# Transposed weights from the host, expert weights loaded during the attention, and query and key parts stored once

**Profiler page.** One profiled execution on the slowest core, in us unless ns is written; L12 is line 12 of the kernel. 1 busy time (PEld: TensorE's weight loads), 2 busy tenths in 40 slices (PEclk: granted clock), 3 DMA queues, 4 the chain that ended last, 5 costly groups with the idle time before them and its releaser, 6 DMA issues. The chain is left out here.

```text
span 1134.4 us, 17313 instructions
## 1 busy us (share of the span) xinstructions
PE 914.0 (81%) x6075; PEld 448.9 (40%) x6075; DVE 710.2 (63%) x1350; ACT 631.1 (56%) x904; POOL 251.5 (22%) x1008
## 2 busy tenths in 40 slices
PE   3654548888788897887888888888789599999998
PEld 2430113434344444444444444444344344444443
DVE  5637778687786876878868688687610234353514
ACT  1532537777787777777877777777676221212110
POOL 3310323133331333323313233132330000000000
PEclk9875558899998989899998899999999599999999
DMA  6640111102111022021210211101100000000000
GB/s 185 201 154 21 42 43 38 59 22 69 61 30 59 29 63 68 23 64 33 64 59 22 69 38 54 59 23 59 54 17 27 0 1 0 10 1 9 1 9 10
DMA packets 38443, 52.50 MB, mean 46 GB/s; under 512 B 4521, under 2 KB 20018, under 8 KB 38322
## 3 DMA queue, kind: packets, MB, share of 16 engines
q1 hardware_dynamic: 38322, 51.07, 14.4%
HBM read 33.56 MB, written 10.49 MB: 39 GB/s over the span
## 5 line engine op out<-in xcount | busy, mean ns | idle before, releaser
L710 DVE TENSOR_SCALAR_CACHE_REDUCE Sc<-ps,thrlow 128x1024 f32<-128x1024 f32 x256 | 327.8, 1281 | 137.5 <-PE ps L846 95.7
L557 ACT ACTIVATE E<-ps 128x1024 f32<-128x1024 f32 x256 | 260.1, 1020 | 162.3 <-PE ps L739 160.3
L846 PE MATMUL ps<-KA,QA 72*128 72x512 bf16 x512 | 178.3, 435 | 139.4 <-DVE Sc L710 134.0
L735 PE MATMUL ps<-QB,KB 127*128 127x512 bf16 x512 | 209.0, 408 | 6.1 <-ACT E L557 3.7
L739 PE MATMUL ps<-away,MK 128*128 128x128 fp8e4 x2048 | 211.6, 228 | 0.0
L739 PEld LDWEIGHTS ps<-away,MK 128*128 128x128 fp8e4 x2048 | 169.1, 103 | 100.3 <-issue 22.2
L546 ACT ACTIVATE MK<-Sc,maskb 128x1024 fp8e4<-128x1024 f32 x144 | 164.3, 1141 | 51.1 <-DVE Sc L710 51.1
L754 PE MATMUL ps<-E,V 128*32 128x512 f32 x1024 | 151.1, 665 | 0.1
L609 DVE TENSOR_SCALAR_CACHE_REDUCE MK<-Sc,thrc 128x1024 fp8e4<-128x1024 f32 x112 | 142.9, 1276 | 0.0
L846 PEld LDWEIGHTS ps<-KA,QA 72*128 72x128 bf16 x512 | 32.9, 104 | 258.2 <-DVE Sc L710 188.0
L1153 PE MATMUL ps<-xe,wT 128*128 128x512 f32 x256 | 120.1, 614 | 0.1
(11 more groups left out here) (204 smaller groups left out, 975.8 us busy)
## 6 DMA issues: line engine op xcount, KB each, us to landing
qk_aug<-qkT SPq DMA_DIRECT2D x24, 384.0 KB, 4.2
QA<-qk_aug SPq DMA_DIRECT2D x32, 144.0 KB
KA<-qk_aug SPq DMA_DIRECT2D x32, 144.0 KB
KS<-qk_aug SPq DMA_DIRECT2D x32, 144.0 KB
QS<-qk_aug SPq DMA_DIRECT2D x32, 144.0 KB
QB<-qk_aug SPq DMA_DIRECT2D x32, 144.0 KB
KB<-qk_aug SPq DMA_DIRECT2D x32, 144.0 KB
KB<-MC SPq DMA_DIRECT2D x32, 104.0 KB
```

Of the source, the lines that this page charges most:

```text
L557: act.activation(T.E[:, g % 4, :], T.pWs[g % 2], ACT.Exp).then_inc(e_ready, 1)
L710: dve.tensor_scalar(T.Sc[:, n % 4, :], T.pA[:, :], T.thrlow[:, 0:1], None, ALU.max, ALU.max, accum_out=T.M[:, i % 3, n:n + 1]).then_inc(a_ ...
L735: nc.tensor.matmul(T.pWs[g % 2][:, c * 512:(c + 1) * 512], T.KB[0:BROWS, e, t * P:(t + 1) * P], T.QB[0:BROWS, e, c * 512:(c + 1) * 512], s ...
L846: last = nc.tensor.matmul(T.pA[:, c * 512:(c + 1) * 512], T.QA[0:KROWS, ea, ta * P:(ta + 1) * P], T.KA[0:KROWS, ea, c * 512:(c + 1) * 512] ...
```

**Old kernel.**

- time, median of 3 runs: 1140.77 us (1140.02 to 1149.47)
- profiled execution, its own time: 1136.08 us
- span of the profile: 1134.4 us
- busy PE, DVE, ACT, POOL: 914.0 (81%), 710.2 (63%), 631.1 (56%), 251.5 us (22%)
- `prepare`, from the start to the attention's first load: 73.02 us
- attention, to the feed-forward's first instruction on its chain of waits: 73.02 to 881.84 us
- feed-forward: from 881.84 us to the end
- HBM read, written: 33.56 MB, 10.49 MB

**Task.**

```python
def attention(x, Wq, Wk, Wv, Wo, bo, adaptive_threshold):
    q = (x @ Wq.T).reshape(B, S, H, D).transpose(0, 2, 1, 3)      # B=2 S=1024 H=16 D=8
    k = (x @ Wk.T).reshape(B, S, H, D).transpose(0, 2, 1, 3)
    v = (x @ Wv.T).reshape(B, S, H, D).transpose(0, 2, 1, 3)
    scores = jnp.einsum('bhqd,bhkd->bhqk', q, k) / jnp.sqrt(D)
    kth = jax.lax.top_k(scores, S // 2)[0][..., -1:]
    keep = (scores >= kth) & (scores >= jnp.clip(adaptive_threshold, 0.0, 1.0))
    attn = softmax(jnp.where(keep, scores, -jnp.inf))
    return jnp.einsum('bhqk,bhkd->bhqd', attn, v).transpose(0, 2, 1, 3).reshape(B, S, H * D) @ Wo.T + bo

def ffn(x_, up, gate, down, router, w_up_s, w_gate_s, w_down_s):    # 8 experts, hidden size 256
    onehot = one_hot(jnp.argmax(x_ @ router.T, axis=-1))
    h = silu(jnp.einsum('bc,ehc->ebh', x_, gate)) * jnp.einsum('bc,ehc->ebh', x_, up)
    y = jnp.einsum('ebc,be->bc', jnp.einsum('ebh,ech->ebc', h, down), onehot)
    return y + silu(x_ @ w_gate_s.T) * (x_ @ w_up_s.T) @ w_down_s.T

h = layernorm(x) * (1 + ca) + sa
x = x + ga * attention(h, ...)
h = layernorm(x) * (1 + cb) + sb
x = x + gb * ffn(h, ...)
```

**Modification.** The host concatenates all weights, transposed, into one array with 128 rows, so that the transposes by TensorE and the copies out go away. The four attention weights come in one transfer at the start; the other 54 tiles and the router are loaded by the attention's queue behind the first pair's loads, straight to their place. Query parts are stored once (3 rows of parts), key parts as the five rows 0, 1, 2, 0, 1; the attention's loads read the query rows three times by a broadcast and the key rows as three overlapping groups of three. The pairs of parts that meet are the same nine, in another order.

```diff
+KEYS = (0, 1, 2, 0, 1)
+STORES = (PARTS, len(KEYS))
@@ prepare, SP queue
-            for n, w in enumerate((wq, wk, wv, wo)):
-                sp.dma_start(nat[:, n, :], w).then_inc(att_loads, 16)
+            sp.dma_start(T.wT[:, 0:4 * C], weights_t[:, 0:4 * C]).then_inc(att_loads, 16)
             sp.dma_start(T.x[:, CT:, :], x[CHUNK:, :].rearrange("(t p) c -> p t c", p=P)).then_inc(x_loaded[1], 16)
-            n = 4
-            for w, ws in ((gate, gate_s), (up, up_s)):
-                sp.dma_start(nat[:, n:n + E * FB, :], w.rearrange("e (f p) c -> p (e f) c", p=P)).then_inc(loads, 16)
-                sp.dma_start(nat[:, n + E * FB:n + (E + 1) * FB, :], ws.rearrange("(f p) c -> p f c", p=P)).then_inc(loads, 16)
-                n += (E + 1) * FB
...
-            sp.dma_start(T.rt_nat[:, :], router).then_inc(loads, 16)
...
-                    for part in range(PARTS):
-                        rows = slice(part * PARTS, (part + 1) * PARTS) if w else slice(part, REP, PARTS)
-                        sp.dma_start(qk_aug[w, rows, b * C:(b + 1) * C, n0:n0 + CHUNK].rearrange("r p n -> p r n"),
-                                     T.qkT[:, w * PARTS + part, :].unsqueeze(1).broadcast_to([P, PARTS, CHUNK])).then_inc(stored[w], 16)
+                    for s in range(len(KEYS) if w else PARTS):
+                        sp.dma_start((k_parts if w else q_parts)[b * H:(b + 1) * H, s, :, n0:n0 + CHUNK],
+                                     T.qkT[:, w * PARTS + (KEYS[s] if w else s), :]).then_inc(stored[w], 16)
@@ prepare, ACT
-            for k in range(1, groups, 2):
-                m = min(4, NWT - 4 * k)
-                act.wait_ge(wt_ready, k + 1)
-                act.activation(T.wT[:, 4 * k * C:(4 * k + m) * C], T.pM[:, 0:m * C], ACT.Copy).then_inc(wt_odd, 1)
@@ prepare, DVE
-            dve.wait_ge(wt_ready, 1)
-            dve.tensor_scalar(T.wT[:, 0:C], T.pO[:, 0:C], float(D) ** -0.5, None, ALU.mult)
-            dve.tensor_copy(T.wT[:, C:4 * C], T.pO[:, C:4 * C]).then_inc(wt_even, 1)
+            dve.wait_ge(att_loads, 16)
+            dve.tensor_scalar(T.wT[:, 0:C], T.wT[:, 0:C], float(D) ** -0.5, None, ALU.mult).then_inc(wq_scaled, 1)
...
-            for k in range(2, groups, 2):
-                m = min(4, NWT - 4 * k)
-                dve.wait_ge(wt_ready, k + 1)
-                dve.tensor_copy(T.wT[:, 4 * k * C:(4 * k + m) * C], T.pO[:, 0:m * C]).then_inc(wt_even, 1)
-            dve.wait_ge(wt_ready, groups + 1)
-            dve.tensor_copy(T.rT[:, :], T.pA[:, 0:E]).then_inc(wt_even, 1)
@@ prepare, PE
-            pe.wait_ge(att_loads, 4 * 16)
-            weights(0)
-            pe.wait_ge(wt_even, 1)
             transpose_xhat(0)
+            pe.wait_ge(att_loads, 16)
+            pe.wait_ge(wq_scaled, 1)
...
-            pe.wait_ge(loads, 7 * 16)
-            for k in range(1, groups):
-                if k >= 3:
-                    pe.wait_ge(*((wt_odd, (k - 1) // 2) if k % 2 else (wt_even, k // 2)))
-                weights(k)
-            nc.tensor.transpose(T.pA[:, 0:E], T.rt_nat[:, :], T.ident[0:E, 0:E]).then_inc(wt_ready, 1)
@@ attention, SP queue
             def load(dst, w, head, s):
-                sp.dma_start(dst, qk_aug[w, :, head * D:(head + 1) * D, :]).then_inc(s, 16)
+                if w:
+                    rows = k_parts[head, 0:PARTS, :, :].rearrange("s d n -> (s d) n")
+                    rows = bass.AP(rows.tensor, rows.offset, [[D * S, PARTS], [S, PARTS * D], [1, S]])
+                else:
+                    rows = q_parts[head, :, :, :].rearrange("s d n -> (s d) n").unsqueeze(0).broadcast_to([PARTS, PARTS * D, S])
+                sp.dma_start(dst, rows).then_inc(s, 16)
...
             for e in range(2):
                 load_a(0, e)
+            sp.dma_start(T.wT[:, 4 * C:], weights_t[:, 4 * C:]).then_inc(w_loaded, 16)
+            sp.dma_start(T.rT[:, :], router_t).then_inc(w_loaded, 16)
...
+            sp.wait_ge(w_loaded, 32)
@@ kernel, arrays on the host
+              "wmod": given["wmod"], "weights_t": np.concatenate([w.T for w in rows], axis=1), "router_t": given["ffn_router"].T}
...
-    qk_aug = nc.dram_tensor("qk_aug", (2, REP, HEADS * D, S), BF16).ap()
+    q_parts = nc.dram_tensor("q_parts", (HEADS, PARTS, D, S), BF16).ap()
+    k_parts = nc.dram_tensor("k_parts", (HEADS, len(KEYS), D, S), BF16).ap()
```

More of the change, by code:

```diff
@@ L42, with prepare @@
 BISECT = 36
-def prepare(nc, T, x, wq, wk, wv, wo, bo, thr, up, gate, down, router, up_s, gate_s, down_s, c_in, wmod, qk_aug):
+def prepare(nc, T, x, bo, thr, weights_t, c_in, wmod, q_parts, k_parts):
     sem = T.sem
-    loads = sem("prep_loads"); att_loads = sem("prep_att_loads"); cload = sem("prep_c_load"); consts = sem("prep_consts")
+    att_loads = sem("prep_att_loads"); cload = sem("prep_c_load"); consts = sem("prep_consts")
     chain_p = sem("prep_chain_pool")
     silu_done = sem("prep_silu"); mod_ready = sem("prep_mod_ready"); mod_done = sem("prep_mod_done")
-    wt_ready = sem("prep_wt_ready"); wt_even = sem("prep_wt_even"); wt_odd = sem("prep_wt_odd")
+    wq_scaled = sem("prep_wq_scaled")
     chain = sem("prep_chain_dve"); chain_a = sem("prep_chain_act")
@@ L59, in prepare @@
     stored = [sem(f"prep_stored{w}") for w in range(2)]
-    nat = T.nat
-    groups = (NWT + 3) // 4
     NCH = B * S // CHUNK
@@ L72, in _ @@
             sp.dma_start(T.x[:, 0:CT, :], x[0:CHUNK, :].rearrange("(t p) c -> p t c", p=P)).then_inc(x_loaded[0], 16)
-            for n, w in enumerate((wq, wk, wv, wo)):
-                sp.dma_start(nat[:, n, :], w).then_inc(att_loads, 16)
+            sp.dma_start(T.wT[:, 0:4 * C], weights_t[:, 0:4 * C]).then_inc(att_loads, 16)
             sp.dma_start(T.x[:, CT:, :], x[CHUNK:, :].rearrange("(t p) c -> p t c", p=P)).then_inc(x_loaded[1], 16)
-            n = 4
-            for w, ws in ((gate, gate_s), (up, up_s)):
-                sp.dma_start(nat[:, n:n + E * FB, :], w.rearrange("e (f p) c -> p (e f) c", p=P)).then_inc(loads, 16)
-                sp.dma_start(nat[:, n + E * FB:n + (E + 1) * FB, :], ws.rearrange("(f p) c -> p f c", p=P)).then_inc(loads, 16)
-                n += (E + 1) * FB
-            sp.dma_start(nat[:, n:n + E * FB, :].rearrange("p (e f) n -> p e (f n)", e=E), down.rearrange("e c h -> c e h")).then_inc(loads, 16)
-            sp.dma_start(nat[:, n + E * FB:n + (E + 1) * FB, :].rearrange("p f n -> p (f n)"), down_s).then_inc(loads, 16)
-            sp.dma_start(T.rt_nat[:, :], router).then_inc(loads, 16)
             for ch in range(NCH):
@@ L88, in _ @@
                     b, n0 = ch * CHUNK // S, ch * CHUNK % S
-                    for part in range(PARTS):
-                        rows = slice(part * PARTS, (part + 1) * PARTS) if w else slice(part, REP, PARTS)
-                        sp.dma_start(qk_aug[w, rows, b * C:(b + 1) * C, n0:n0 + CHUNK].rearrange("r p n -> p r n"),
-                                     T.qkT[:, w * PARTS + part, :].unsqueeze(1).broadcast_to([P, PARTS, CHUNK])).then_inc(stored[w], 16)
+                    for s in range(len(KEYS) if w else PARTS):
+                        sp.dma_start((k_parts if w else q_parts)[b * H:(b + 1) * H, s, :, n0:n0 + CHUNK],
+                                     T.qkT[:, w * PARTS + (KEYS[s] if w else s), :]).then_inc(stored[w], 16)
             for w in range(2):
-                sp.wait_ge(stored[w], NCH * PARTS * 16)
+                sp.wait_ge(stored[w], NCH * STORES[w] * 16)
         @block.gpsimd
@@ L155, in copy_parts @@
                     if ch:
-                        act.wait_ge(stored[w], ch * PARTS * 16)
+                        act.wait_ge(stored[w], ch * STORES[w] * 16)
                     act.activation(T.qkT[:, w * PARTS:(w + 1) * PARTS, :],
@@ L289, in _ @@
             pe.wait_ge(consts, 1)
[L291 to L295, removed]
             def transpose_xhat(ch):
@@ L330, in _, with attention @@
                 transpose_parts(ch)
-            pe.wait_ge(loads, 7 * 16)
-            for k in range(1, groups):
-                if k >= 3:
-                    pe.wait_ge(*((wt_odd, (k - 1) // 2) if k % 2 else (wt_even, k // 2)))
-                weights(k)
-            nc.tensor.transpose(T.pA[:, 0:E], T.rt_nat[:, :], T.ident[0:E, 0:E]).then_inc(wt_ready, 1)
-def attention(nc, T, qk_aug):
+def attention(nc, T, weights_t, router_t, q_parts, k_parts):
     sem = T.sem
@@ L364, in attention @@
     fb_ready, fb_copied, fb_chain = sem("fb_ready"), sem("fb_copied"), sem("fb_chain")
-    settled = sem("settled")
+    settled, w_loaded = sem("settled"), sem("ffn_weights_loaded")
     FBT = 3 + 5 * BISECT
@@ L1252, in sb @@
         return ctx.enter_context(nc.sbuf_tensor(name, shape, dt))
-    T.nat = sb("nat", [P, NWT, C], F32)
     T.cT = sb("cT", [P, B], F32)
@@ L1267, in place_prepare @@
     T.qkT = sb("qkT", [P, 2 * PARTS, CHUNK], BF16)
-    T.rt_nat = sb("rt_nat", [E, C], F32)
 def place_attention(T, nc, ctx):
@@ L1344, in place_feed_forward, with build @@
     T.ohT = sb("ohT", [E, CHUNK], BF16)
```

(35 more changed lines are left out.)

**After the run.** Change in run time: +9.2%.

The changed kernel takes 1243.42 us (median of 6 runs, 1238.17 to 1246.96) against 1143.55 us of the kernel before (1140.02 to 1150.93): a ratio of 1.0917, with a 95% interval of 1.0871 to 1.0963. The profiled execution took 1246.83 us, its span is 1245.1 us.

A forecast was written before the change was run, and what follows sets the result against it. The prediction took the unoverlapped first stage to shorten the whole, with the attention keeping its pace. It took 6.5 us there and 1 us from simpler load patterns off 1140.77 us: 1133 us, range 1124 to 1140.

The forecast's parts named there:

- The first stage: Stage before the attention, overlapped by nothing: ends 6.5 us earlier and shortens the whole if the attention keeps its pace.
- The second part of x: Start of the first stage: lands 2 to 3 us earlier than 11.50 us, with one weight transfer ahead instead of four.
- 3 us were forecast: VectorE's chain at the start: earlier x plus the dropped 0.55 us weight copy, together about 3 us.
- the last key stores, 66.5 us: End of the first stage: with the transposes gone these stores set it, at about 66.5 us including the handover.
- the old stores: End of the first stage before the change: six stores per chunk, said to take 1.4 us each to issue.
- The 0.6 us assumed for a new store: End of the first stage: issue time of each of eight smaller stores per chunk, the last about 3.5 us behind the last copy.
- The attention: Stage after the first: its loads keep their 72 rows and bytes, and it was assumed to keep its pace.
- simpler patterns: Attention's loads: might issue faster and cut some of TensorE's 12.6 us wait for query loads; counted as 1 us.
- The loads that land later: Attention: overlapping and broadcast reads land 2 us later in 16 pairs, 32 us less 7.5, about 1165 us; slower chance 0.07.
- The weights: Expert weights, loaded behind the first pair's loads: have the whole attention to arrive in.

**Why the prediction was wrong.**

**The main cause.** The changed kernel took 9.17% longer (interval 8.71 to 9.63%) because its loads of query and key parts ran on about three DMA engines. The new patterns have the three copies as their outermost size, and the DMA share in a burst of loads fell from 0.48 to 0.20 of 16 engines, the rate from 151 to 75 GB/s; in one such burst exactly 3 packets were under way for 86% of the time. Six such loads stand in a row for every pair of heads; the last two landed late, and TensorE waited 102.3 us for them over the attention, where it had waited 12.6 us. With the rows put in the order (part and dimension, copy), so that the outermost size is 24 and all else is as changed, the wait was 5.5 us and the kernel took 1131.01 us, 0.6% less than before (interval 0.2 to 1.0%) and inside the forecast range of 1124 to 1140 us.

**The first stage, said to end 6.5 us earlier and to shorten the whole by that: the mechanism was right, the size a little off.** It ended 4.86 us earlier, at 68.16 instead of 73.02 us. The second part of x was said to land 2 to 3 us earlier; it came 1.07 us earlier (10.43 for 11.50 us), although the expert weights no longer followed behind it. So the parts were ready 1.35 us earlier, at 62.20 instead of 63.55 us, where 3 us were forecast. The end was forecast as the last key stores, 66.5 us; they set it, with the last of them issued at 65.94 us, 3.7 us behind the last copy, and the first load followed 5.96 us behind that copy, as forecast. One reading on the way was wrong: the old stores were said to take 1.4 us each to issue, but that row merges nine issues with the wait between two chunks. The last six alone, in the timeline of the kernel before from 62 us on:

```profile
62.23 5.01 SPq L91 DMA_DIRECT2D qk_aug<-qkT  x6
```

That is 0.8 us each. The 0.6 us assumed for a new store was met all the same: the last eight took 5.05 us. And of the 4.86 us only 2.19 us reached the attention's first matmul, which started 7.43 us after its first load instead of 4.76 us.

**The attention, said to keep its pace since its loads keep their 72 rows and their bytes, with perhaps 1 us saved by simpler patterns: this step failed.** Rows and bytes were the same, and the issue was indeed cheaper (0.68 us instead of 0.73). But rows and bytes don't tell on how many engines a transfer runs, here about three instead of about eight by the DMA shares in a burst, and TensorE waited 89.7 us longer for the query loads. The attention grew by 112.69 us, from 808.82 to 921.51 us.

**The loads that land later, named as the strongest way to a slower end at about 1165 us: right in kind, too small in size.** The chance of 0.07 was for any slower end. The delay was priced as 2 us for each of 16 pairs, without the loads queued ahead. Six of 144 KB take 11.8 us at 75 GB/s and 5.9 us at 151 GB/s, so that by this estimate each pair loses 5.9 us. Over 15 pairs that is 89 us, and the wait grew by 89.7 us.

**The rest of the 112.69 us.** 23 us of the attention's growth are not this wait. 2.7 us of them lie ahead of the first matmul, as said above. Part of the others is TensorE's clock: the attention's 5232 matmuls were busy for 656.56 us instead of 639.20, 17.4 us more, at a mean granted clock of 0.84 instead of 0.88. Around the 7.59 us wait of one pair the granted clock reads so (from:to, length, busy us and instructions of PE, PEld (TensorE's loading of weights), DVE, ACT and POOL, then granted clock, DMA share, GB/s):

```profile
322.00:328.00 6.00, 5.71 (x77) 3.47 (x76) 4.43 (x11) 4.19 (x6) 1.50 (x8) 1.00 0.21 74
336.40:341.00 4.60, 4.60 (x22) 1.68 (x22) 1.29 (x2) 1.87 (x3) 0.00 (x0) 0.50 0.17 64
341.50:345.00 3.50, 3.50 (x31) 2.34 (x30) 2.62 (x6) 3.12 (x6) 0.00 (x0) 1.00 0.00 0
```

It was 1.00 (2.4 GHz) ahead of the wait, 0.50 (1.2 GHz) in the 4.6 us behind it, and 1.00 again later. The two matmuls that took 0.61 us ahead of the wait took 1.03 us behind it. The Trainium skill, "TensorE: Matmul & The Clock Gate", section "Part 1: The HAM clock gate", tells of a gate that halves the clock after idle time; the trace agrees. How much of the 17.4 us lay on the path, and what the other engines' start after each wait added, wasn't measured.

**Which wait it was.** The query loads' semaphore was shared with the key loads, and the search's matmuls read only the keys; in the trace of the changed kernel no matmul reads these query loads at all. With the slow loads left as they were and the query loads on a semaphore of their own, waited for only where they are read, the kernel took 1141.26 us, ratio 1.003 to the kernel before (interval 0.9989 to 1.0071). So the slow loads cost some 10 us by themselves, by the medians (1141.26 against 1131.01 us with the rows reordered); they cost 100 us more through one wait for data that isn't needed there.

**The weights, said to have the whole attention to arrive in: right.** The weights' part alone took 1139.08 us, ratio 0.9995 to the kernel before (interval 0.9964 to 1.0025). The background transfer of 3456 KB did no harm; the 3.0 us by which its first stage ended earlier is within the spread of the runs.

**What to carry to other kernels.**

When a transfer's pattern is rewritten, compare its outermost size before and after, not only rows and bytes: put copies and small groups inside and a large divisible size outside, and read the DMA share in a burst as a count of engines. The count holds while transfers queue up, as with 0.20 here; with 24 outermost the share was only 0.49 to 0.53, as the issues came too slowly to keep more engines busy. A wait in a burst is priced by all transfers queued ahead of it on the same engines. A semaphore shared by several loads makes the reader of the first wait for the last: give a load that only a rare branch reads a semaphore of its own.

**What the runs showed of the hardware.**

A queue with few engines holds up its issuer too: behind six loads on about three engines an issue took up to 2.40 us, where the same load is otherwise issued in 0.69 us and the old one, behind six loads too, was issued in 0.73 us. And a transfer of 3456 KB beside the attention's start, at about 300 GB/s (303 from 73 to 85 us in the changed kernel, 289 from 75 to 87 us with the weights' part alone), did no measurable harm: the weights' part alone took 0.9995 of the time before.
